# Query projection of a decoder layer as seven two-by-two block products per head pair, with the queries kept in DRAM

## The chip, the core and the metric

One core of one Trainium2 chip runs the whole kernel in one launch. The metric is the device time in microseconds (us) of that launch; lower is better. Between runs of one kernel it moves by some tenths of a per cent.

## What is computed

```python
x = x + linear_attention(layernorm(x), Wq, bq, Wo, M, z)     # 16 x 64 tokens, width 512
x = x + cross_attention(layernorm(x), ctx, Wq, Wk, Wv, Wo)
x = x + expert_mix(layernorm(x), router_weight, router_bias, expert_bias)

def cross_attention(latents, context, Wq, Wk, Wv, Wo):       # the part that changes
    hidden = concat([context, latents], axis=1)              # 128 keys per batch
    q = (latents @ Wq).reshape(b, 64, 4, 8, 128)             # 32 heads of 128
    k = (hidden @ Wk).reshape(b, 128, 4, 128)                # 4 key groups
    v = (hidden @ Wv).reshape(b, 128, 4, 128)
    attn = softmax(einsum('bqhgd,bkhd->bhgqk', q, k) / sqrt(128))
    return einsum('bhgqk,bkhd->bqhgd', attn, v).reshape(b, 64, 4096) @ Wo
```

All tensors are float32.

## The kernel before, in words

The 1024 tokens are eight tiles of 128 rows; a tile is two batches. A float32 product is made of three fp32r products: each operand is split into a high part (a copy by ScalarE, `high`, L874) and a low part (the difference, by VectorE, `low`, L1150), and `PARTS` names the three pairs (high, high), (high, low), (low, high). So a product over 512 input columns is 4 chunks times 3 parts, 12 matmuls of 128x512.

The program is five streams, one for each engine, in an order written out by hand and held together by semaphores. No scheduler moves anything.

1. Context values and keys, transposes of `x`, the memory branch (linear attention), then the values and keys of the latent rows (`values`, `keys`; 8 products each of 12 matmuls). Keys and values go to DRAM through four SBUF slots (`save_kv`, L912).
2. The queries of the first half of the tokens for key group 0: `queries` (L694) is 12 matmuls for one head and one half (512 tokens). Eight heads run ahead of the attention loop. ScalarE stores a query block scaled (`save_queries`, L890).
3. 32 attention steps, `step(g, t)` for key group g and tile t (n = 8g + t). On TensorE a step is: scores (8 small matmuls, one bank per batch), one query product for a later step (`next_queries(0)`), the output projection of the step before (`project`, 24 matmuls), the transposes of the probabilities (8), a second query product, and the product with the values (6 matmuls, L847, one half per batch). VectorE takes the row maxima (L1398), the scaling of the probabilities (L1406), the low parts of the values, at t = 0 the low parts of eight `Wo` heads (`wo_low`), adds the projection to `resid` (L1419), then makes the low parts of the transposed probabilities `pT` for which the value product waits, and of its result `oT`, for which the next projection waits. ScalarE has the exponentials and the high parts in the same order.
4. The last four steps (t = 4 to 7 of g = 3) have no query product, since all are made. From t = 2 of that group the steps carry the expert stage for the tiles that are done (`expert_norm`, `expert_max`, `expert_top`, `scale_expert`, `add_mix`), and a tail ends it.

GpSimd folds weights early and computes `rstd` (`root`, L467). SyncE issues the loads in order, each behind its wait (`step` in the sync stream, L411): keys, values, a 512 KB piece of `Wq` per head pair, and `Wo`.

Of the kernel before, what the change touches and what calls it, by code (L numbers as in the profile page):

```python
# [5 lines left out]
def decoder_layer(  # L6
# [68 lines left out]
    vals_dram = nc.dram_tensor("vals_dram", (2, NTOK, KV * P), F, kind="Internal").ap()  # L75

    ctx = ExitStack()
    with ctx:
# [7 lines left out]
        xnT = sb("xnT", [P, 2, KC, NTOK], R)  # L86
        regA = sb("regA", [P, 2, 4096], R)

        lower = ExitStack()
        rawk = sb("rawk", [P, 4096], F, lower)  # L90
        lower.close()
        oT = sb("oT", [P, 2, 2, GH, P], R)
        regC = sb("regC", [P, 2, 4096], R)


        resid = sb("resid", [P, NT, D])
        raw16 = sb("raw16", [P, 4096])
# [9 lines left out]
        rrow = sb("rrow", [P, 2, 4])  # L107


# [4 lines left out]
        qb = sb("qb", [P, 4 * P], F, first)  # L114
        wofold = sb("wofold", [P, 2, KC, P], F, first)
        wofT = sb("wofT", [P, 2, D], R, first)
        memT = sb("memT", [P, 2, P], R, first)
        mem = sb("mem", [P, MH // 2, P], F, first)
        xn = sb("xn", [P, 2, D], F, first)
        kvout = sb("kvout", [P, 2, D], F, first)  # L120
        x_stats = sb("x_stats", [P, NT, 6], F, first)
        x_meanvar = sb("x_meanvar", [P, NT, 2], F, first)
        x_vareps = sb("x_vareps", [P, NT], F, first)
        x_rstd = sb("x_rstd", [P, NT], F, first)
        first.close()


        second = ExitStack()
        qT = sb("qT", [P, 2, 8, GH, S], F, second)
        wq_raw = sb("wq_raw", [P, KC, 2 * P], F, second)  # L130
        k_ring = sb("k_ring", [P, 4, 2, P], F, second)
        v_raw = sb("v_raw", [P, 2, 2, P], F, second)
        v_ring = sb("v_ring", [P, 2, 2, 2, P], R, second)
        probs = sb("probs", [P, 2, 4, P], F, second)
        pT = sb("pT", [P, 2, 2, 4 * P], R, second)
        second.close()
# [4 lines left out]
        wq = regA[:, :, :].rearrange("p a (h k n) -> p a h k n", h=GH, k=KC)  # L141
        wkv1 = regB[:, :, :].rearrange("p a (w k n) -> p a w k n", w=2, k=KC)
        memwo = regB[:, :, :].rearrange("p a (m n) -> p a m n", m=MH)
        wqaT = regC[:, :, :].rearrange("p a (m k n) -> p a m k n", m=MH, k=KC)
        wkv2 = regC[:, :, :].rearrange("p a (w k n) -> p a w k n", w=2, k=KC)
        wo = regC[:, :, :].rearrange("p a (h n) -> p a h n", h=GH)
# [9 lines left out]
        kv_slots = (qneg[:, :], qb[:, :], kvout[:, 0, :], kvout[:, 1, :])  # L156
# [5 lines left out]
        def e_late(i):  # L162

            return qT[:, 0, i, :, :].rearrange("p h s -> p (h s)")
# [13 lines left out]
        e_both = regA[:, 0, 0:2 * D].rearrange("p (a n) -> p a n", a=2)  # L178
        e_wT = regA[:, 1, 0:2 * P].rearrange("p (r n) -> p r n", r=2)
        e_split = regA[:, 1, 2 * P:4 * P].rearrange("p (r n) -> p r n", r=2)  # L180
# [21 lines left out]
        kv_written = [sem(f"kv_written{i}") for i in range(4)]  # L202
# [21 lines left out]
        wq_hi = sem("wq_hi")  # L224
        wq_lo = sem("wq_lo")
# [6 lines left out]
        q_saved = sem("q_saved")  # L232
# [52 lines left out]
        mm_order += [("vlat", t) for t in range(NT)] + [("klat", i) for i in range(NT)] + [("xq", h) for h in range(GH)]  # L285
# [40 lines left out]
        def mix_bank(e):  # L326
            return bank[2] if e == 0 else bank[6]

        def y_bank(t):
            return bank[4] if t % 2 else bank[7]  # L330

# [7 lines left out]
        def _(sp):  # L339
# [42 lines left out]
            sp.dma_start(wo_raw, wo_rows[:, 0:GH, :]).then_inc(wo_loaded, 16)  # L382
            sp.wait_ge(rden_ready, 2 * NT)
            for w in range(2):
                load_wkv(w)
            sp.wait_ge(sig_lo, 2 * NT)
            for j in range(4):
                if j:
                    sp.wait_ge(wq_lo, j)
                sp.dma_start(wq_raw[:, :, :], wq_rows[:, :, 2 * j * P:(2 * j + 2) * P]).then_inc(wq_loaded, 16)  # L390

            for r in range(4):
                sp.wait_ge(kv_written[r], 16 * 8)
# [14 lines left out]
            for t in range(2):  # L408
                load_v(0, t)

            def step(g, t, last, first_step=False):  # L411

                n = 8 * g + t
                if not (last and t >= 5):
                    if not first_step:
                        sp.wait_ge(scores_done, 2 * n)
                    load_k(g + (t + 3) // 8, (t + 3) % 8)
                if not (last and t >= 6):
                    sp.wait_ge(v_lo, n + 1)
                    load_v(g + (t + 2) // 8, (t + 2) % 8)  # L420
                if last:
                    return
                if t == 1:
                    sp.wait_ge(wo_lo, 8 * g + 8)
                    sp.dma_start(wo_raw, wo_rows[:, bass.ds(8 * g + 8, GH), :]).then_inc(wo_loaded, 16)
                if 1 <= t <= 4:
                    j = t - 1
                    sp.wait_ge(wq_lo, 4 * g + 4 + j)
                    sp.dma_start(wq_raw[:, :, :],
                                 wq_rows[:, :, bass.ds((g + 1) * (GH * P) + 2 * j * P, 2 * P)])\  # L430
# [1057 lines left out]
```

## Time and profile before

| | |
|---|---|
| runs | 735.8, 737.59, 737.63 us; median 737.59 |
| the profiled execution's own time | 735.52 us |
| its span (first to last instruction) | 733.2 us |
| granted TensorE clock, mean | 0.992 |
| busy: TensorE matmul, VectorE, ScalarE, GpSimd | 717.1, 408.8, 354.9, 42.4 us |
| matmuls | 3658 |
| queues of the DMA engines | 56.98 MB, 78 GB/s over the span |

The span is what the rows below add up to; the profiled execution's own time is 2.3 us more. TensorE is busy 98% of the span, so its own rows tell the stages apart, and for each stage the question is which other engine would be late if TensorE had less to do.

### The profile page before, as it was taken

What the parts mean: (1) busy time and instruction counts of PE and PEld (TensorE: products, weight loads), DVE (VectorE), ACT (ScalarE), POOL (GpSimd) and SP (SyncE); (2) the same over time, 40 slices, a digit from 0 to 9 for tenths busy, and PEclk for the clock granted to TensorE, in tenths of its full rate; (3) what the DMA queues carried; (4) which work ended last, traced back from release to release, by engine and by line L of the source; (5) the groups of instructions that cost most, each with busy time, mean ns of one, the idle gap of its engine ahead of it and who ended that gap; (6) DMA issues with size and microseconds to landing.
All of it is one profiled execution on the core that took longest, in us unless ns stands there. A gap on an engine that the chain in (4) does not pass through costs nothing.

```text
span 733.2 us, 10766 instructions
## 1 busy us (share of the span) xinstructions
PE 717.1 (98%) x3658; PEld 598.9 (82%) x3658; DVE 408.8 (56%) x917; ACT 354.9 (48%) x1034; POOL 42.4 (6%) x41
## 2 busy tenths in 40 slices
PE   8999999998999999999999999999999999999996
PEld 7888788887888788888888888888888888888774
DVE  3764966767102545544565554464545446467886
ACT  4454744554324554444554454464544456444541
POOL 0186200000000000000000000000000000000000
PEclk9999999999999999999999999999999999999997
DMA  9888300004432231200051110013121001000101
GB/s 325 318 282 290 133 0 1 2 0 158 156 117 73 73 109 43 86 16 22 15 165 43 43 50 19 17 47 124 43 51 49 14 21 43 18 1 30 36 16 58
DMA packets 48626, 56.98 MB, mean 78 GB/s; under 512 B 3216, under 2 KB 29840, under 8 KB 48592
## 3 DMA queue, kind: packets, MB, share of 16 engines
q1 hardware_dynamic: 43984, 48.15, 20.3%
q10 hardware_dynamic: 4608, 8.39, 3.1%
q8 instruction: 20, 0.33, 0.2%
q14 instruction: 14, 0.11, 0.1%
HBM read 46.04 MB, written 10.49 MB: 77 GB/s over the span
## 4 chain that ended last, share of the span: by engine, by line
PE 88%; DVE 6%; issue 2%; ACT 2%; POOL 1%; POOLq 0%; DVEq 0%; ACTq 0%
PE bank L697 24%; PE bank L718 20%; PE bank L523 17%; PE bank L795 7%; PE bank L847 6%; PE bank L667 6%; PE bank L829 4%; PE bank L514 2%; PE bank L636 1%; DVE probs L1406 1%; PE bank L602 1%; PE bank L558 1%; DVE negmax L1398 1%; PE bank L756 1%; DVE oT L1150 1%
## 5 line engine op out<-in xcount | busy, mean ns | idle before, releaser
L697 PE MATMUL bank<-xnT,regA 128*128 128x512 f32 x768 | 190.4, 398 | 0.0
L718 PE MATMUL bank<-regC,oT 128*128 128x512 f32 x768 | 180.0, 390 | 1.4 <-DVE oT L1150 1.4
L718 PEld LDWEIGHTS bank<-regC,oT 128*128 128x128 f32 x768 | 143.8, 188 | 31.5 <-DVE oT L1150 1.8
L697 PEld LDWEIGHTS bank<-xnT,regA 128*128 128x128 f32 x768 | 140.2, 188 | 27.9
L1075 ACT ACTIVATE probs<-bank,negmax 128x128 f32<-128x128 f32 x256 | 89.8, 377 | 53.2 <-DVE negmax L1398 53.2
L1150 DVE TENSOR_TENSOR oT<-bank,oT 128x512 fp32r<-128x512 f32 x64 | 44.2, 691 | 73.1 <-ACT oT L874 72.9
L874 ACT CAST pT<-bank 128x512 fp32r<-128x512 f32 x64 | 34.9, 590 | 94.3 <-PE bank L829 94.0
L892 ACT ACTIVATE qT<-bank 128x512 f32<-128x512 f32 x64 | 39.3, 614 | 73.8 <-PE bank L697 73.8
L523 PE MATMUL bank<-regC,xnT 128*128 128x512 f32 x288 | 70.3, 396 | 0.0
L795 PEld LDWEIGHTS bank<-k_ring,qT 128*128 128x128 f32 x512 | 62.0, 191 | 3.8 <-ACT qT L892 1.1
L795 PE MATMUL bank<-k_ring,qT 128*128 128x128 f32 x512 | 62.4, 275 | 0.7 <-ACT qT L892 0.7
L523 PEld LDWEIGHTS bank<-regC,xnT 128*128 128x128 f32 x288 | 52.8, 188 | 10.6
L1419 DVE TENSOR_TENSOR resid<-resid,bank 128x512 f32<-128x512 f32 x31 | 21.3, 686 | 69.0 <-PE bank L718 69.0
L1075 ACT ACTIVATION_READ_ACCUMULATOR probs<-bank,negmax 128x1 f32 x256 | 55.5, 217 | 0.0
L847 PE MATMUL bank<-pT,v_ring 128*128 128x512 f32 x192 | 49.4, 392 | 0.0
L667 PE MATMUL bank<-regB,regA 128*128 128x512 f32 x192 | 48.8, 405 | 0.0
L1150 DVE TENSOR_TENSOR pT<-bank,pT 128x512 fp32r<-128x512 f32 x64 | 41.4, 685 | 10.3 <-ACT pT L874 10.1
L1406 DVE TENSOR_TENSOR probs<-probs,rrow 128x512 f32<-128x512 f32 x64 | 44.3, 692 | 2.2
L470 POOL TENSOR_TENSOR rstd<-vareps,neg_half 128x1 f32<-128x1 f32 x16 | 8.8, 550 | 633.9 <-DVE vareps L1163 633.9
L667 PEld LDWEIGHTS bank<-regB,regA 128*128 128x128 f32 x192 | 36.9, 194 | 8.7
L874 ACT CAST oT<-bank 128x512 fp32r<-128x512 f32 x64 | 37.5, 585 | 11.8 <-PE bank L847 5.9
L847 PEld LDWEIGHTS bank<-pT,v_ring 128*128 128x128 f32 x192 | 36.0, 188 | 8.2
(120 smaller groups left out, 795.9 us busy)
## 6 DMA issues: line engine op xcount, KB each, us to landing
raw<-in_L_attn_Wo SPq DMA_DIRECT2D x8, 1024.0 KB, 6.9
raw<-in_L_xattn_Wo SPq DMA_DIRECT2D x4, 2048.0 KB, 9.2
wq_raw<-in_L_xattn_Wq SPq DMA_DIRECT2D x16, 512.0 KB, 4.3
k_ring<-keys_dram SPq DMA_DIRECT2D x32, 128.0 KB, 2.3
v_raw<-vals_dram SPq DMA_DIRECT2D x64, 64.0 KB, 2.3
rawk<-in_L_xattn_Wv SPq DMA_DIRECT2D x4, 512.0 KB, 4.1
rawk<-in_L_xattn_Wk SPq DMA_DIRECT2D x4, 512.0 KB, 8.5
resid<-in_x SPq DMA_DIRECT2D x4, 512.0 KB, 11.5
```

The source lines that it names most:

```text
L523: last = nc.tensor.matmul(mm_bank(k)[:, :], left(a, c), right(b, c), start=i == 0, stop=i == len(terms) - 1)
L667: last = nc.tensor.matmul(y_bank(t)[:, :], sigT[:, a, m, (t % 4) * P:(t % 4 + 1) * P], memwo[:, b, m, :], start=m == 0 and i == 0, stop=m ...
L697: last = nc.tensor.matmul(k_bank[:, :], wq[:, a, head, c, :], xnT[:, b, c, half * HALF:(half + 1) * HALF], start=i == 0, stop=i == 3 * KC - 1)
L718: last = nc.tensor.matmul(bank[7][:, :], oT[:, parity, a, h, :], wo[:, b, h, :], start=h == 0 and i == 0, stop=h == GH - 1 and i == 2)
L795: last = nc.tensor.matmul(bank[bb][:, p * P:(p + 1) * P], qT[:, half, (2 * t + bb) % 8, 2 * p:2 * p + 2, :] .rearrange("p h s -> p (h s)") ...
L829: last = nc.tensor.transpose(bank[bb][:, p * P:(p + 1) * P], probs[:, bb, p, :], ident[:, :])
L847: last = nc.tensor.matmul(bank[4 + bb][:, :], v_ring[:, t % 2, bb, a, :], pT[:, bb, b, :], start=i == 0, stop=i == 2)
L874: return nc.scalar.copy(dst, src)
L892: nc.scalar.mul(qT[:, half, :, head, :], k_bank[:, :].rearrange("p (b s) -> p b s", b=8), SCALE)\
L1075: last = nc.scalar.activation(probs[:, bb, p, :], bank[bb][:, p * P:(p + 1) * P], ACT.Exp, bias=negmax[:, bb, p:p + 1], accum_out=rowsum[: ...
L1150: return nc.vector.tensor_tensor(dst, src, high.bitcast(F), ALU.subtract)
L1406: nc.vector.tensor_tensor(probs[:, bb, :, :], probs[:, bb, :, :], rrow[:, bb, :].unsqueeze(2).broadcast_to([P, 4, P]), ALU.mult).then_inc( ...
```

## The change

**Seven products.** For a pair of heads the weight is a two-by-two block matrix (two halves of the 512 input columns, two heads), the normalised tokens are one too (two input halves, two token halves), and the Winograd form of Strassen's scheme makes the four query blocks of seven block products instead of eight. A block product (`pair_product`) has 256 input columns, 2 chunks times 3 parts, 6 matmuls. There are 16 pairs: 16 x 7 x 6 = 672 matmuls where there were 64 x 12 = 768.

- Sums of token blocks (T1 to T4) once: eight VectorE operations of 1024 columns, and their high and low parts.
- Per pair, sums of weight blocks: GpSimd's `form_sums`, four operations of 256 columns, which start when VectorE has made the pair's first low part (`direct_low`); then high and low parts (`summed_high`, `summed_low`: one of 256 columns and two of 512). The buffer of raw weights is one pair deep; `load_pair(p + 2)` waits for the last low part of pair p + 1.
- Per pair, seven VectorE sums of 512 columns out of PSUM (`sum_u2` to `sum_12`) and one ScalarE copy (`copy_1`).
- The queries go to DRAM (two stores of 512 KB a pair) and come back, 512 KB a step. Their scale moves into the keys.
- Four whole pairs and two products of a fifth run ahead of the loop (`LEAD = 4`); in the loop each step has three or four products. All 16 pairs are done in step 22. From step 23 on, `project` runs six heads before the transposes of the probabilities and two after them.
- SBUF is laid out anew: three slots for keys and values instead of four, `wo` in another region, one `oT` buffer instead of two. In the last group `scale_expert` and `add_mix` move by a step. `memory_query(15)` moves one step up.

```diff
+            X, Y, Z = bank[2], bank[3], bank[6]
+            def pair_product(p, k_bank, i, right):
+                for j, (c, (a, b)) in enumerate((c, ab) for c in range(2) for ab in PARTS):
+                    last = nc.tensor.matmul(k_bank[:, :], forms[:, p[1], a, i, c, :], right(b)[:, c, :],
+                                            start=j == 0, stop=j == 5)
+                last.then_inc(q_done, 1)
...
+            for p in range(LEAD + 1):
+                pair = (p, p % 2)
+                product_1(pair)
...
+                product_6(pair)
+                if p == LEAD:
+                    break
+                product_2(pair)
...
+                product_7(pair)
...
+                product_4(pair)
+                product_5(pair)
+                product_3(pair)
...
+                early = range(GH) if pair else range(GH - 2)
                 if not first_step:
                     if t == 0:
-                        project(g - 1, 7, 1, True)
+                        project(g - 1, 7, True, early)
                     else:
-                        project(g, t - 1, (t - 1) % 2, False)
+                        project(g, t - 1, False, early)
...
+                else:
+                    project(g - (t == 0), (t - 1) % 8, t == 0, range(GH - 2, GH))
                 pe.wait_ge(v_lo, n + 1)
```

```diff
+            def load_pair(p):
+                sp.wait_ge(form_lo, 4 * p)
+                sp.dma_start(wq_raw[:, :, :], wq_rows[:, :, bass.ds(p * (2 * P), 2 * P)]).then_inc(wq_loaded, 16)
...
+            def form_sums(p):
+                pool.wait_ge(form_lo, 4 * p + 1)
+                nc.gpsimd.tensor_tensor(diff[:, :, :], raw_part(0, 0), raw_part(0, 1), ALU.subtract)\
+                    .then_inc(form_summed, 1)
...
+            for p in range(LEAD + 1):
+                if p:
+                    direct_low(p + 1, (p + 1) % 2)
+                sum_u2(p)
+                if p < LEAD:
+                    sum_11(p)
+                summed_low(p + 1, (p + 1) % 2)
+                if p < LEAD:
+                    sum_u3(p)
+                for h in range(2 * p, min(2 * p + 2, GH)):
+                    wo_low(0, h)
...
+                if p < LEAD:
+                    sum_21(p)
+                    sum_22(p)
+                    sum_u4(p)
+                    sum_12(p)
```

The order of VectorE ahead of the loop, for one head pair (`u`, `m` are partial sums, `forms` the split weights, `qbuf` the staged queries). Before, the whole stage of eight heads:

```order
L1150 TENSOR_TENSOR regA<-wq_raw,regA 128x1024 x4
L1150 TENSOR_TENSOR regC<-raw,regC 128x512 x6
L1150 TENSOR_TENSOR v_ring<-v_raw,v_ring 128x2x128
L1150 TENSOR_TENSOR regC<-raw,regC 128x512 x2
```

and now one of the four pairs:

```order
L1341 TENSOR_TENSOR forms<-wq_raw,forms 128x512
L1544 TENSOR_TENSOR u<-m,bank 128x512
L1544 TENSOR_TENSOR qbuf<-m,bank 128x8x64
L1341 TENSOR_TENSOR forms<-diff,forms 128x256
L1341 TENSOR_TENSOR forms<-wq_raw,forms 128x512 x2
L1544 TENSOR_TENSOR u<-u,bank 128x512
L1341 TENSOR_TENSOR regA<-raw,regA 128x512 x2
L1544 TENSOR_TENSOR qbuf<-u,bank 128x8x64 x2
L1544 TENSOR_TENSOR u<-u,bank 128x512
L1544 TENSOR_TENSOR qbuf<-u,bank 128x8x64
```

Where VectorE had thirteen operations for eight heads it has thirteen for each pair, and the three `forms` rows behind the first wait for GpSimd.

TensorE in a late step of the last group (the step with the expert stage and no query product). Before:

```order
L795 MATMUL bank<-k_ring,qT 128x128 x8
L718 MATMUL bank<-regC,oT 128x512 x24
L744 MATMUL bank<-ident,raw 128x128 x4
L764 MATMUL bank<-ident,regA 128x128
L829 MATMUL bank<-ident,probs 128x128 x8
L756 MATMUL bank<-raw 128x64 x4
L777 MATMUL bank<-regA 128x512 x2
L847 MATMUL bank<-pT,v_ring 128x512 x6
```

and now:

```order
L946 MATMUL bank<-k_ring,qbuf 128x128 x8
L877 MATMUL bank<-regA,oT 128x512 x18
L898 MATMUL bank<-ident,raw 128x128 x4
L918 MATMUL bank<-ident,forms 128x128
L973 MATMUL bank<-ident,probs 128x128 x8
L910 MATMUL bank<-raw 128x64 x4
L928 MATMUL bank<-forms 128x512 x2
L877 MATMUL bank<-regA,oT 128x512 x6
L998 MATMUL bank<-pT,v_ring 128x512 x6
```

The projection's last six matmuls now stand between the transposes of the probabilities and the product with the values.

VectorE in the same step now, from the scaling of the probabilities on:

```order
L1728 TENSOR_TENSOR probs<-probs,rrow 128x512
L1341 TENSOR_TENSOR v_ring<-v_raw,v_ring 128x2x128
L1703 TENSOR_TENSOR raw<-raw,bank 128x512
L1748 TENSOR_TENSOR resid<-resid,bank 128x512
L1341 TENSOR_TENSOR pT<-bank,pT 128x512 x2
```

The sum into `resid`, which waits for the whole projection, still stands ahead of the two low parts of `pT`.

## Rows read from the trace of the kernel before

**Rows 1.** The page: busy time by engine, and the chain's shares by engine

```profile
PE 717.1 (98%) x3658; PEld 598.9 (82%) x3658; DVE 408.8 (56%) x917; ACT 354.9 (48%) x1034; POOL 42.4 (6%) x41
PE 88%; DVE 6%; issue 2%; ACT 2%; POOL 1%; POOLq 0%; DVEq 0%; ACTq 0%
```

**Rows 2.** Timeline of PE, latent keys to step 1: start us, us, engine, line, op, tiles, shape

```profile
199.37 21.92 PE L523 MATMUL bank<-xnT,regC 128*128 128x512 f32 x96
221.13 21.92 PE L697 MATMUL bank<-xnT,regA 128*128 128x512 f32 x96
243.74 2.05 PE L795 MATMUL bank<-k_ring,qT 128*128 128x128 f32 x16 [0.69 <-ACT qT L892]
...
254.21 1.95 PE L795 MATMUL bank<-k_ring,qT 128*128 128x128 f32 x16
```

**Rows 3.** Timeline of PE, one step of the loop (n = 2)

```profile
269.22 1.95 PE L795 MATMUL bank<-k_ring,qT 128*128 128x128 f32 x16
270.92 3.02 PE L697 MATMUL bank<-xnT,regA 128*128 128x512 f32 x12
273.77 5.61 PE L718 MATMUL bank<-regC,oT 128*128 128x512 f32 x24
279.22 1.03 PE L829 MATMUL bank<-ident,probs 128*128 128x128 f32 x8
280.01 3.00 PE L697 MATMUL bank<-xnT,regA 128*128 128x512 f32 x12
282.85 1.54 PE L847 MATMUL bank<-pT,v_ring 128*128 128x512 f32 x6
```

**Rows 4.** Timeline of DVE, the step n = 8 (t = 0, g = 1)

```profile
360.72 1.28 DVE L1398 TENSOR_REDUCE negmax<-bank 128x4 f32<-128x512 f32 x2
...
364.66 0.69 DVE L1406 TENSOR_TENSOR probs<-probs,rrow 128x512 f32<-128x512 f32 x1
...
365.75 5.10 DVE L1150 TENSOR_TENSOR regC<-raw,regC 128x512 fp32r<-128x512 f32 x8
370.76 0.68 DVE L1419 TENSOR_TENSOR resid<-resid,bank 128x512 f32<-128x512 f32 x1
371.36 1.28 DVE L1150 TENSOR_TENSOR pT<-bank,pT 128x512 fp32r<-128x512 f32 x2
```

**Rows 5.** Timeline of ACT, the same step

```profile
365.04 5.08 ACT L874 CAST regC<-raw 128x512 fp32r<-128x512 f32 x8
```

**Rows 6.** Timelines of PE and DVE, the step n = 29 (no query product)

```profile
675.79 1.95 PE L795 MATMUL bank<-k_ring,qT 128*128 128x128 f32 x16
677.49 5.73 PE L718 MATMUL bank<-regC,oT 128*128 128x512 f32 x24
...
684.87 0.68 DVE L1419 TENSOR_TENSOR resid<-resid,bank 128x512 f32<-128x512 f32 x1
685.47 1.28 DVE L1150 TENSOR_TENSOR pT<-bank,pT 128x512 fp32r<-128x512 f32 x2
...
687.91 1.95 PE L795 MATMUL bank<-k_ring,qT 128*128 128x128 f32 x16
```

**Rows 7.** Timelines of POOL and DVE, GpSimd sums and VectorE beside them

```profile
49.25 1.35 POOL L486 TENSOR_TENSOR wofold<-raw 128x512 f32<-128x512 f32 x1
...
72.02 0.69 DVE L1273 SCALAR_TENSOR_TENSOR sig<-qb,qneg 128x512 f32<-128x512 f32 x1 [1.42 <-ACT qneg L987]
...
75.18 2.41 POOL L481 TENSOR_TENSOR raw<-raw 128x1024 f32<-128x1024 f32 x1 [1.33 <-PE bank L592]
...
76.44 1.70 DVE L1273 SCALAR_TENSOR_TENSOR sig<-qb,qneg 128x512 f32<-128x512 f32 x1 [0.50 <-ACT qneg L987]
```

**Rows 8.** The page, DMA issues: tile<-tensor, count, KB each, us to landing

```profile
wq_raw<-in_L_xattn_Wq SPq DMA_DIRECT2D x16, 512.0 KB, 4.3
...
rawk<-in_L_xattn_Wk SPq DMA_DIRECT2D x4, 512.0 KB, 8.5
```

**Rows 9.** Timeline of DVE, the tail

```profile
723.19 0.74 DVE L1383 SCALAR_TENSOR_TENSOR raw<-raw,wq_raw,resid 128x512 f32<-128x512 f32 x1
```

More of the change, by code:

```diff
@@ L385, in _ @@
                 load_wkv(w)
[L386 to L393, printed above, removed]
+            load_pair(1)
+            for r in range(3):
+                sp.wait_ge(kv_written[r], kv_count(r, 32))
             def load_k(g, t):
@@ L409, in _ @@
                 load_v(0, t)
+            for p in range(LEAD):
+                load_pair(p + 2)
+                store_pair(0, p, p)
+            sp.wait_ge(q_stored[0], 16 * LEAD)
+            load_pair(LEAD + 2)
             def step(g, t, last, first_step=False):
@@ L416, in step @@
                         sp.wait_ge(scores_done, 2 * n)
+                    if t == 7:
+                        for f in range(2):
+                            sp.wait_ge(q_stored[f], 64 * g + 128)
                     load_k(g + (t + 3) // 8, (t + 3) % 8)
+                if not (last and t == 7):
+                    if last and t >= 5:
+                        sp.wait_ge(scores_done, 2 * n)
+                    load_q(g + (t + 1) // 8, (t + 1) % 8)
                 if not (last and t >= 6):
@@ L437, in _ @@
                 step(g + 1, 0, False)
+            for t in range(1, NT):
+                step(2, t, False)
+            step(3, 0, False)
             def store(t):
@@ L687, in _ @@
                 pe.wait_ge(tr_used, tr("latent", t) + 1)
-                values(mm("vlat", t), wkv2, xnT, t)
+                values(mm("vlat", t), wkv2, xn_cols, t)
             pe.wait_ge(wkv_lo, 4 * KC)
             for i in range(NT):
-                keys(mm("klat", i), wkv2, xnT, i // KV, i % KV)
-            def queries(k_bank, head, half, done):
-                for i, (c, (a, b)) in enumerate((c, ab) for c in range(KC) for ab in PARTS):
-                    last = nc.tensor.matmul(k_bank[:, :], wq[:, a, head, c, :],
-                                            xnT[:, b, c, half * HALF:(half + 1) * HALF],
-                                            start=i == 0, stop=i == 3 * KC - 1)
-                last.then_inc(done, 1)
@@ L856, in _ @@
             for t in range(1, NT):
+                step(2, t, False)
+            step(3, 0, False)
+            for t in range(1, NT):
                 step(KV - 1, t, True)
-            project(KV - 1, NT - 1, 1, False)
+            project(KV - 1, NT - 1, False)
             expert_transposes(NT - 2)
@@ L1126, in _ @@
                 step(g + 1, 0, False)
+            for t in range(1, NT):
+                step(2, t, False)
+            step(3, 0, False)
             for t in range(1, NT):
@@ new lines, in sum_into, with staged, by_batch, sum_u2 @@
+            def sum_into(dst, left, k_bank):
+                nc.vector.tensor_tensor(dst, left, k_bank, ALU.add).then_inc(q_summed, 1)
+            def staged(half, head):
+                return q_stage[:, half, :, head, :]
+            def by_batch(rows):
+                return rows[:, :].rearrange("p (b s) -> p b s", b=8)
+            def sum_u2(p):
+                dve.wait_ge(q_done, 7 * p + 2)
+                dve.wait_ge(q_copied, p + 1)
+                if follows(p, 1):
+                    dve.wait_ge(q_summed, 7 * p)
+                sum_into(u2[:, :], m1[:, :], bank[3][:, :])
@@ L1447, in _ @@
             for t in range(1, NT):
+                step(2, t, False)
+            step(3, 0, False)
+            for t in range(1, NT):
                 step(KV - 1, t, True)
+            scale_expert(NT - 4)
+            add_mix(NT - 4)
+            scale_expert(NT - 3)
             dve.wait_ge(proj_done, KV * NT)
```

607 lines of the change are left out of this document (414 added, 193 removed).

## The prediction

> **What bounds the kernel now.** I read the page first: TensorE is busy 717 of 733 us and holds 88% of the chain that ended last [rows 1], so its timeline is the kernel. The reader should see four stretches in it. (1) Up to 221.13 us: context, memory branch, latent values and keys. (2) 221.13 to 254.21: eight head products and step 0, 33.1 us [rows 2]. (3) Steps that start exactly 15.01 us apart (254.21, 269.22, and so on, 22 of them from n = 1 to the start of n = 23 at 584.4) with no gap: scores 1.70, query product 2.85, projection 5.45, transposes 0.79, query product 2.84, values 1.38 [rows 2, 3]. (4) The last group, in which a step without query product takes 12.12 us [rows 6]. A matmul of 128x512 costs (221.13 - 199.37) / 96 = 0.2267 us [rows 2], a block product of six 1.36, a pair of heads 9.5.
>
> **What is taken away.** 96 matmuls x 0.2267 = 21.8 us, all of them on TensorE, all on the path. The rest of this text asks where TensorE gets something to do in their place, or has to wait.
>
> **Ahead of the loop and step 0.** TensorE now has 30 products here (40.8 us) where it had 16 (21.8). VectorE's independent operations of 512 columns follow each other at 0.64 us (5.10 / 8) [rows 4], ScalarE's too (5.08 / 8) [rows 5]. Three chains run through a pair's turn, counted from the start of its `direct_low`:
> - The weights' chain: low part 0.7; GpSimd's four sums; ScalarE's high part 0.6; last low part 0.7; load of the next pair 4.3 [rows 8]; high part 0.6. GpSimd takes 1.35 us for 512 columns and 2.41 for 1024 [rows 7], so 0.8 for 256 by a straight line (estimate); four with their hand-overs are 3.4.
> - The lock: a VectorE operation with both inputs in SBUF took 1.70 us instead of 0.69 while a GpSimd sum ran, and ended 0.55 us after that sum did [rows 7]: it had waited for it. `forms` low parts are of that kind, the sums out of PSUM are not. Two low parts (0.4 and 0.7) fall between the four sums, so the chain is about 0.8 to 1.1 longer. The Trainium skill (SBUF — State Buffer, "SBUF: two separate sides") says the same as a rule: the shared ports are an exclusive lock against a VectorE operation with two SBUF inputs, held for the whole instruction. The trace agrees with its 1.01 us; without the rule the forecast below would be 3.5 us lower.
> - Together: last low part at 6.4, load landed at 10.7, next `direct_low` at 11.5.
> - VectorE's own work in the turn, thirteen operations, is about 8 us, but four of them stand behind the last low part and the third product waits for one: 9.0, so TensorE ends the pair at 10.4.
>
> So a pair's turn is 11.5 us against TensorE's 9.5. Pair 0 has its weights early but VectorE comes to it 4.8 us late, from the low parts of T3 and T4 (1.2 each, twice the 512-column price), and ends it at 12.75. Three turns more: 47.25. TensorE starts the scores of step 0 at 48.9; VectorE is then still on the forms of pair 5 until 53.0, and takes the row maxima only after them, then two sums that wait for products; the probabilities are ready at 56.6 and 57.5, and step 0 ends at 62.0, where TensorE alone would have needed 40.8 + 10.7 = 51.5. Against the 33.1 of before this is **+28.9**, 10.5 of it waiting. Bounds: TensorE's own pace (+18.4), and a landing of 8.5 us instead of 4.3 in each of three turns, as loads of the same size had elsewhere (+41.5) [rows 8]; I take 4.3, the row of this very buffer.
>
> **Steps 1 to 22.** Odd steps have four products as before had two of twelve matmuls: 15.0. Even steps have three: 13.65. In a t = 0 step VectorE has one more sum ahead of the eight `Wo` low parts, behind which the `resid` sum and `pT` stand; the first `pT` low part ended 12.7 us into that step and TensorE wanted it at 13.6 [rows 3, 4]. Now it ends at 13.35 and is wanted at 12.25: 1.15 us in each of two steps. 11 x 15.0 + 11 x 13.65 + 2.3 = 317.6, where 22 x 15.01 = 330.2: **-12.6**. VectorE gets 4.3 us more work in an odd step (to about 11.5 of 15) and 2.6 in an even one; the late forms end near 10.3, and the `pT` low parts have 2 us of room.
>
> **Steps 23 to 31.** No filler is left. A step without one is 9.3 us of TensorE, and the projection ends with its last two heads after the transposes. VectorE's order then decides: the `resid` sum waits for the whole projection, and `pT` stands behind it. Today `resid` and both `pT` parts follow one another at 0.6 us and are done before the values' product [rows 6]. Now: projection ends at 8.0 in the step, `resid` 8.05, first `pT` part ready at 9.35, second at 9.95, values 9.4 to 10.75. A step takes 10.7 instead of 9.3. With the expert stage (t from 3): row maxima 3.6, probabilities 6.6 and 7.5, transposes to 7.9, router 8.8, mix 9.35, two heads 10.85, `resid` and `pT` 12.2, end 13.55, where it was 12.12 [rows 6]. At n = 24 the eight `Wo` low parts come on top: they end 11.5 us into the step, `resid` and the `pT` parts follow to 12.7 and 13.3 [rows 4], and nothing on TensorE covers them any more: 14.1. Sum: 10.7 (n = 23), 14.1, 11.1 (router transposes), 12.1, 5 x 13.55 = 115.8. Before, the same nine steps ended at 675.79 + 3 x 12.12 = 712.1 and took 712.1 - 584.4 = 127.7: **-12.0**; the filler's absence alone would have given more, 1.4 a step and 4.8 at n = 24 are lost, 16 in all.
>
> **Tail and start.** Two expert scalings of 0.74 leave the chain of the tail [rows 9]: **-1.3** (bounds -1.5 and 0). With three slots the first `Relu` of the memory branch waits for the last key's write: 0 to 1.2, I take **+0.5**. Query loads: 512 KB a step, a step ahead of use, and stores: hidden by 13 us of step against 4.3 of landing; only before n = 24 do store and load follow each other (8.6 plus a key load, of 10.7).
>
> Sum: 28.9 - 12.6 - 12.0 - 1.3 + 0.5 = +3.5 us on the span of 733.2. Its execution took 735.52, the median of the runs is 737.59, 2.1 above it; against the median the forecast is **741**.
>
> **Rivals.**
> - *The lead runs at TensorE's pace* (faster). If GpSimd's sums and the loads hide, the lead and step 0 lose 1 instead of 10.5: 731.5. For it: DMA queues are nearly idle there, and I took one median landing. Against: the buffer is one pair deep, so a load can't start before the last low part; even with landing at 3 us the turn is 10.2. It decides where the turn falls below 9.5. Chance 0.19; a half-way case, 736 to 737, has 0.2.
> - *The loop's VectorE becomes late* (slower). If the lock stretches the probabilities' scaling and the forms so far that `pT` misses its turn, each odd step grows. GpSimd works 3.4 us in each, beside two scalings and three low parts with both inputs in SBUF. The price is 1 us for each collision: 11 us, 752. It decides where the last form ends later than 12.3 in the odd step. Against: 2 us of room, worked out above. Chance 0.12.
> - *Queries come back late*: stores of 1 MB a pair and loads in one queue behind 2 MB of `Wo`. It would cost some us in steps t = 1 and 2 and before each group, three times 3: 750. Chance 0.05, with the former.
>
> **The numbers.** A difference of less than 0.3% (2.2 us) can't be told from none here. Forecast 741, chance 0.44, its own range 738 to 746. Faster (under 735.4): the first rival and a little of the half-way case, 0.27. Same: the rest of that case and the lower edge of the forecast, 0.22. Slower: 0.51. The range leaves out the outer half of each rival: 730 to 750.
>
> **What would show it.** Right: turns of 11 to 12 us between the first products of pairs 1 to 4, with TensorE waiting for `forms` or VectorE's sums; step starts alternately 15.0 and 13.6 apart; in steps 23 to 31 gaps ahead of the values' product that end with `pT` behind `resid`; n = 24 about 14 us. Wrong: turns of 9.5, gapless late steps, or gaps in the odd steps of the loop.

## The result and the profile after

The changed kernel took **743.6 us** (median of 4 runs, 742.4 to 744.5) against 737.6 before: a ratio of 1.008 with an interval of 1.006 to 1.010, slower by 6.0 us. The profiled execution took 744.54 with a span of 742.7, the longest of the four; its span is 9.5 us above that of before, so the stretches below add up to more than the medians differ by.

| stretch (us) | before | forecast | after |
|---|---|---|---|
| start of the latent keys | 199.4 | +0.5 | 202.4 (+3.0) |
| end of the latent keys to step 1 | 33.1 | 62.0 | 58.5 |
| steps 1 to 22 | 330.2 | 317.6 | 315.8 |
| steps 23 to 31 | 127.7 | 115.8 | 123.05 |
| tail | 21.1 | 19.8 | 21.1 |
| sum of the differences | | +3.5 | +9.4 |

The page of the changed kernel, busy time and chain (before: [rows 1]). TensorE is on 79% of the chain instead of 88%; VectorE and "issue" have 3 points more each, the DMA 2 and GpSimd 1. "Issue" is time for which the profile shows no engine or transfer that was waited for.

```profile
PE 700.6 (94%) x3562; PEld 582.4 (78%) x3562; DVE 513.9 (69%) x1089; ACT 350.4 (47%) x1042; POOL 98.9 (13%) x105
...
PE 79%; DVE 9%; issue 5%; DMA 2%; ACT 2%; POOL 2%; SPq 0%; POOLq 0%; DVEq 0%; ACTq 0%
```

The timeline of TensorE after, the lead from its first product to step 1 (before: [rows 2]). The rows of 12 matmuls with a wait are a pair's third product and the next pair's first.

```profile
225.05 1.63 PE L808 MATMUL bank<-xnT,forms 128*128 128x512 f32 x6 [0.73 <-ACT qb L1096]
...
234.13 3.03 PE L808 MATMUL bank<-xnT,forms 128*128 128x512 f32 x12 [0.64 <-DVE qbuf L1544]
...
244.61 3.01 PE L808 MATMUL bank<-xnT,forms 128*128 128x512 f32 x12 [0.64 <-DVE qbuf L1544]
...
255.06 3.02 PE L808 MATMUL bank<-xnT,forms 128*128 128x512 f32 x12 [0.65 <-DVE qbuf L1544]
...
265.86 3.06 PE L808 MATMUL bank<-xnT,forms 128*128 128x512 f32 x12 [0.98 <-DVE qbuf L1544]
268.75 1.52 PE L808 MATMUL bank<-regC,forms 128*128 128x512 f32 x6
270.11 1.95 PE L946 MATMUL bank<-k_ring,qbuf 128*128 128x128 f32 x16
...
282.75 1.95 PE L946 MATMUL bank<-k_ring,qbuf 128*128 128x128 f32 x16
```

Turns of 10.48, 10.45 and 10.80 us, each with one wait for `sum_21` (in the third a low part of the values, 0.42 us, stands ahead of it too). VectorE in one of those turns, from the low parts of the S blocks on (L1341 `forms`): the two `Wo` lows (`regA`) stand between `sum_u3` and `sum_21`, which is the first of the two sums at 243.87.

```profile
240.86 1.29 DVE L1341 TENSOR_TENSOR forms<-wq_raw,forms 128x512 fp32r<-128x512 f32 x2
242.07 0.68 DVE L1544 TENSOR_TENSOR u<-u,bank 128x512 f32<-128x512 f32 x1
242.66 1.29 DVE L1341 TENSOR_TENSOR regA<-raw,regA 128x512 fp32r<-128x512 f32 x2
243.87 1.28 DVE L1544 TENSOR_TENSOR qbuf<-u,bank 128x512 f32<-128x512 f32 x2
```

The loop is as forecast: odd steps 14.95, even ones 13.58, the two t = 0 steps 14.58, with no gap on TensorE but one of 0.73 ahead of the values' product in each t = 0 step. Then the late steps. TensorE at n = 24 and 25, and below it at n = 29 with VectorE's rows (before: [rows 6]); L877 is the projection, L998 the values' product.

```profile
616.41 1.63 PE L877 MATMUL bank<-regA,oT 128*128 128x512 f32 x6
622.16 2.90 PE L998 MATMUL bank<-pT,v_ring 128*128 128x512 f32 x6 [4.12 <-issue]
624.86 2.94 PE L946 MATMUL bank<-k_ring,qbuf 128*128 128x128 f32 x16
...
684.95 0.66 PE L898 MATMUL bank<-ident,raw 128*128 128x128 f32 x4 [0.36 <-DVE raw L1363]
...
688.43 1.55 PE L877 MATMUL bank<-regA,oT 128*128 128x512 f32 x6
691.41 1.63 PE L998 MATMUL bank<-pT,v_ring 128*128 128x512 f32 x6 [1.43 <-issue]
```

```profile
690.02 0.69 DVE L1748 TENSOR_TENSOR resid<-resid,bank 128x512 f32<-128x512 f32 x1 [2.57 <-PE bank L877]
690.62 1.28 DVE L1341 TENSOR_TENSOR pT<-bank,pT 128x512 fp32r<-128x512 f32 x2
```

The two heads end, `resid` starts, both `pT` lows follow; the product starts when the first of them is done. At n = 24 VectorE's eight `Wo` lows stand ahead of all three:

```profile
615.96 4.90 DVE L1341 TENSOR_TENSOR regA<-raw,regA 128x512 fp32r<-128x512 f32 x8
620.78 0.68 DVE L1748 TENSOR_TENSOR resid<-resid,bank 128x512 f32<-128x512 f32 x1
621.38 1.28 DVE L1341 TENSOR_TENSOR pT<-bank,pT 128x512 fp32r<-128x512 f32 x2
```

There the product took 2.90 us for 1.63. The stretches around it, PE busy in the second column and the granted clock behind POOL's busy time:

```profile
613.00:619.00 6.00, 5.04 (x27) 3.91 (x25) 5.04 (x11) 6.00 (x20) 0.00 (x0) 1.00 0.42 124
619.00:622.00 3.00, 0.00 (x0) 0.00 (x0) 3.00 (x7) 1.19 (x3) 0.00 (x0) 0.68 0.00 0
622.00:628.00 6.00, 5.84 (x24) 5.26 (x25) 2.90 (x6) 1.64 (x5) 0.00 (x0) 0.59 0.26 71
```

In the 4.12 us without a matmul the clock fell from 2.4 to 1.2 GHz. Microsecond by microsecond the granted clock is 1.00 from 619 to 620, 0.55 in the next, 0.50 and 0.53 up to 627 and 1.00 behind that: about 7 us at the lower level, two of them still in the gap.

### The profile page after: what moved, and what is told of

Same layout as the page of the kernel before. It is cut to its first block, busy times and chain, and to the rows that moved or that the text cites. A ratio compares the mean times of both kernels' runs of the same rounds, so it can differ in the third digit from the quotient of the medians.

```text
span 742.7 us, 10999 instructions
## 1 busy us (share of the span) xinstructions
PE 700.6 (94%) x3562; PEld 582.4 (78%) x3562; DVE 513.9 (69%) x1089; ACT 350.4 (47%) x1042; POOL 98.9 (13%) x105
## 4 chain that ended last, share of the span: by engine, by line
PE 79%; DVE 9%; issue 5%; DMA 2%; ACT 2%; POOL 2%; SPq 0%; POOLq 0%; DVEq 0%; ACTq 0%
PE bank L877 20%; PE bank L808 18%; PE bank L632 14%; PE bank L946 6%; PE bank L998 6%; PE bank L778 5%; PE bank L973 4%; PE bank L623 1%; DMA raw<-in_L_attn_Wo 1%; DVE probs L1728 1%; PE bank L745 1%; DVE negmax L1710 1%; PE bank L711 1%; DVE forms L1341 1%; PE bank L667 1%
## 5 line engine op out<-in xcount | busy, mean ns | idle before, releaser
L877 PE MATMUL bank<-regA,oT 128*128 128x512 f32 x768 | 182.6, 391 | 1.4 <-DVE oT L1341 1.4
L877 PEld LDWEIGHTS bank<-regA,oT 128*128 128x128 f32 x768 | 143.1, 188 | 31.2 <-DVE oT L1341 1.8
L808 PE MATMUL bank<-xnT,forms 128*128 128x512 f32 x384 | 97.2, 397 | 3.6 <-DVE qbuf L1544 2.9
L808 PEld LDWEIGHTS bank<-xnT,forms 128*128 128x128 f32 x384 | 70.0, 188 | 19.1 <-DVE qbuf L1544 4.6
L808 PE MATMUL bank<-regC,forms 128*128 128x512 f32 x288 | 74.9, 398 | 0.7 <-DVE qbuf L1544 0.7
L998 PE MATMUL bank<-pT,v_ring 128*128 128x512 f32 x192 | 51.1, 403 | 17.0 <-issue 17.0
L946 PEld LDWEIGHTS bank<-k_ring,qbuf 128*128 128x128 f32 x512 | 63.2, 194 | 2.7
L946 PE MATMUL bank<-k_ring,qbuf 128*128 128x128 f32 x512 | 63.2, 277 | 0.0
L808 PEld LDWEIGHTS bank<-regC,forms 128*128 128x128 f32 x288 | 52.3, 188 | 10.8 <-DVE qbuf L1544 1.1
L998 PEld LDWEIGHTS bank<-pT,v_ring 128*128 128x128 f32 x192 | 36.0, 192 | 28.4 <-issue 21.4
L1341 DVE TENSOR_TENSOR oT<-bank,oT 128x512 fp32r<-128x512 f32 x64 | 43.7, 691 | 17.7 <-ACT oT L1028 17.7
L632 PEld LDWEIGHTS bank<-regC,xnT 128*128 128x128 f32 x256 | 47.9, 190 | 9.6
L584 POOL TENSOR_TENSOR diff<-wq_raw 128x256 f32<-128x256 f32 x16 | 11.8, 736 | 306.6 <-DVE forms L1341 306.6
```

The lines of the kernel that those rows point to most:

```text
L632: last = nc.tensor.matmul(mm_bank(k)[:, :], left(a, c), right(b, c), start=i == 0, stop=i == len(terms) - 1)
L808: last = nc.tensor.matmul(k_bank[:, :], forms[:, p[1], a, i, c, :], right(b)[:, c, :], start=j == 0, stop=j == 5)
L877: last = nc.tensor.matmul(bank[7][:, :], oT[:, a, h, :], wo[:, b, h, :], start=h == 0 and i == 0, stop=h == GH - 1 and i == 2)
L946: last = nc.tensor.matmul(bank[bb][:, p * P:(p + 1) * P], q_ring[:, t % 2, p, bb, :, :].rearrange("p h s -> p (h s)"), k_ring[:, t % 4, :, ...
L998: last = nc.tensor.matmul(bank[4 + bb][:, :], v_ring[:, t % 2, bb, a, :], pT[:, bb, b, :], start=i == 0, stop=i == 2)
L1341: return nc.vector.tensor_tensor(dst, src, high.bitcast(F), ALU.subtract)
```

## Experiments

Each ran beside the kernel before on the same chip; the rows come from four chips, on which the medians of before were 736.4 to 737.9, so a microsecond between two rows says little and the ratios are safer. Times are medians.

| run | us | ratio to before |
|---|---|---|
| sum behind `pT` | 728.9 | 0.988 [0.986, 0.991] |
| heads together | 727.9 | 0.988 [0.985, 0.990] |
| the first, and `Wo` copies spread | 729.1 | 0.989 [0.987, 0.991] |
| write slots turned | 743.9 | 1.009 [1.006, 1.013] |
| `Wo` lows early in the lead | 744.6 | 1.009 [1.005, 1.013] |
| small sums | 742.9 | 1.007 [1.004, 1.009] |
| `Wo` lows early, small sums | 738.5 | 1.001 [0.999, 1.003] |
| small folds | 742.3 | 1.006 [1.004, 1.008] |
| small folds, slots turned | 739.4 | 1.001 [1.000, 1.003] |
| late steps rearranged | 720.7 | 0.977 [0.974, 0.979] |
| the same, slots turned | 720.2 | 0.977 [0.975, 0.980] |

### The late steps

**Sum behind `pT`.**

```diff
-if not first_step: add_projection()      # waits for proj_done
+if p is not None and not first_step: add_projection()
 for bb in range(2):                      # the two pT lows
...
+if p is None: add_projection()
```

> Only the order on VectorE in the steps 23 to 31 differs from the changed kernel: the `resid` sum, which waits for the whole projection, stands behind the two `pT` lows instead of ahead of them. Theory (the sum is what the values product waits for): the 1.43 us of idle TensorE ahead of the values product goes in each of the steps 23 and 25 to 31, and 0.6 in step 24, where the eight `Wo` lows still stand ahead; 8 x 1.4 + 0.6 = 11.8, so 732 against 743.6, steps 27 to 31 about 12.9 each instead of 14.3. Rival (the values product waits for ScalarE's `pT` highs or for the values, and VectorE only happens to be late): the idle time stays near 1.4 a step and the time within 1 us of 743.6.

Measured 728.9, 14.7 us under the changed kernel. (Its profile is of the slowest of the four executions, 735.11 us; that one lost its time at the start, see below, and not in the late steps.) The same place, n = 29:

```profile
684.02 1.55 PE L877 MATMUL bank<-regA,oT 128*128 128x512 f32 x6
685.41 1.52 PE L998 MATMUL bank<-pT,v_ring 128*128 128x512 f32 x6
```

No gap. The steps in us, from one step's scores to the next's:

| n | 23 | 24 | 25 | 26 | 27 | 28 to 30 |
|---|---|---|---|---|---|---|
| changed | 11.19 | 15.14 | 12.80 | 12.61 | 13.93 | 14.3 |
| sum behind `pT` | 9.50 | 13.57 | 11.42 | 10.92 | 12.70 | 12.65 |
| heads together | 10.76 | 15.13 | 12.30 | 11.27 | 11.62 | 11.7 |
| and `Wo` spread | 9.51 | 10.27 | 14.89 | 10.94 | 12.68 | 12.65 |
| all three | 9.50 | 10.30 | 10.89 | 11.05 | 12.11 | 11.6 |

The gap was worth 1.65 to 1.7 at n = 23, 26 and 28 to 30 where it stood printed as 1.43, since a row's end is modelled and the gap is measured from it: 688.43 + 6 x 0.2267 = 689.79, and the product began at 691.41, 1.62 later. At n = 27 it was worth 1.2. At n = 24 the product began 0.6 sooner in the step, as expected; the rest of that step's 1.57 is the clock, which fell later, so that the product took 1.95 instead of 2.90 and the scores of n = 25 3.29 instead of 2.94. The nine steps together lost 14.3 us where 11.8 were expected. The theory holds and the rival falls.

**Heads together.**

```diff
-early = range(GH) if pair else range(GH - 2)
+early = range(GH)
...
-    else:
-        project(g - (t == 0), (t - 1) % 8, t == 0, range(GH - 2, GH))
```

> The other half of the same edit is undone: in the steps 23 to 31 all eight heads of the projection run ahead of the transposes, the `resid` sum stays ahead of the `pT` lows. Theory (order of the sum, not the split as such): the sum no longer waits, but nothing of TensorE's lies between the transposes and the values product where there is no expert stage, so steps 24 to 26 come out within 0.5 of the changed kernel, steps 27 to 31 save 0.7 to 1.0 each because the expert products now fill in; 3 to 5 us in all, 739 to 741. Rival (the split of the projection is the whole loss): 1.4 in each of nine steps, 731. Rival (the split is a gain in itself): slower than 743.6 by 3 to 8.

Measured 727.9, a gain of 15.7: over three times what I expected. For n = 24 and 25 I was right (nothing, 0.5), for n = 26 not (1.3 instead of at most 0.5), and for the expert steps wrong: 2.3 at n = 27 and 2.65 in those behind it instead of 0.7 to 1.0. The time alone would fit the rival that the split is the whole loss (731), but not its 1.4 in every step. Step n = 30 of this kernel:

```profile
684.03 5.70 PE L877 MATMUL bank<-regA,oT 128*128 128x512 f32 x24
689.57 0.60 PE L898 MATMUL bank<-ident,raw 128*128 128x128 f32 x4
690.01 0.27 PE L918 MATMUL bank<-ident,forms 128*128 128x128 f32 x1
690.12 1.04 PE L973 MATMUL bank<-ident,probs 128*128 128x128 f32 x8
691.11 1.08 PE L910 MATMUL bank<-raw 128*128 128x64 f32 x8
691.99 0.71 PE L928 MATMUL bank<-forms 128*128 128x512 f32 x2
692.57 1.63 PE L996 MATMUL bank<-pT,v_ring 128*128 128x512 f32 x6
```

Besides the gap before the values' product, the waits of 0.36 for the normalised rows (L1363) and 0.16 for the probabilities are gone: the two heads' 1.36 us cover the chain row maxima, exponentials, normalised rows. So an expert step wants the whole projection early. A step without expert products wants two heads late: at n = 23 this kernel takes 10.76 and the one before 9.50, and its remaining gap of 1.01 is not the sum's, which ended at 605.99, but that of the `pT` copies, for which VectorE waited until 606.36. One edit of the change, split by heads with the sum left in place, had a cost on each side.

**`Wo` copies of n = 24 spread**, on top of the first run: on VectorE three lows ahead of the `pT` lows, two behind, one behind the `oT` lows, two behind the next row maxima; ScalarE likewise.

```diff
-    for h in range(GH): wo_low(g, h)
+    for h in range(3 if last_wo else GH): wo_low(g, h)
...
+    if last_wo: wo_low(g, 3); wo_low(g, 4)        # behind pT
...
+    if last_wo: wo_low(g, 5)                      # behind oT
+    if last_group and t == 1: wo_low(g, 6); wo_low(g, 7)
```

> The order of the kernel before this one in the same set (the sum behind the `pT` lows), and in step 24 alone the eight copies of `Wo` spread: three highs and lows ahead of the `pT` copies, two behind them, three behind the `oT` copies (the last two lows behind the next negated maxima). Theory (step 24 is held by VectorE's eight `Wo` lows, and the lower clock of steps 24 and 25 comes from the 4.12 us that TensorE idled there): step 24 goes from about 14.5 to 10.5 and step 25 loses another 1 because its scores run at the full clock; 5 to 6 us below the kernel with the sum moved alone, about 726. Rival (the clock drop has another cause): the granted clock between 619 and 628 stays near 0.6 and the gain is 3 to 4.

Step 24 fell to 10.27, as expected, yet the time did not move: step 25 rose by 3.5. TensorE there:

```profile
629.25 0.46 PE L889 MATMUL bank<-ident,raw 64*128 64x64 f32 x4 [2.27 <-DMA raw<-in_L_ffn_expert_bias]
629.65 2.93 PE L877 MATMUL bank<-regA,oT 128*128 128x512 f32 x6
```

The load of the router's rows goes to the buffer of the raw `Wo` and waits for its eighth low part, which was now late; it landed 5 us after it. The gap came back one step on, and a low clock with it (2.93 for 1.63). In step 24 itself the drop is gone: with a gap of 0.53 the product took 1.61 and the scores behind it 1.95, and the granted clock is 1.00 from 618 to 624. So the rival (another cause, with a clock near 0.6) falls, though the gain that went with it did not come.

**Late steps rearranged**: sum behind `pT`, `Wo` spread, whole projection early from n = 27, and the router's transposes behind the values' product.

```diff
+whole = pair is not None or (last_group and t >= 3)
+early = range(GH) if whole else range(GH - 2)
...
-if last_group and t == 1: router_transposes()     # ahead of the late heads
...
+if last_group and t == 1: router_transposes()     # behind the values' product
```

> The steps 23 to 31 as the runs so far suggest: the `resid` sum behind the `pT` lows; the projection of all heads ahead of the transposes in the steps 27 to 31 and split as in the change in 23 to 26; the `Wo` copies of step 24 spread; the router's transposes behind the values product of step 25, so that the product does not wait for the load of the router's rows, which the spread copies of `Wo` delay. Nothing is left out of the computation. Theory: 9.5, 10.3, 11.4, 10.9 for the steps 23 to 26 and 11.7 for 27 to 31, that is 100.6 against 123.05 of the changed kernel and about 109 with the sum moved alone; 720 to 723. Rival (a wait given back somewhere else, as the 2.27 us for the router's load in step 25 was): 724 to 727.

Measured 720.7, steps 23 to 31 in 100.2 us (100.6 expected, 123.05 in the change). Step 24:

```profile
614.09 1.62 PE L877 MATMUL bank<-regA,oT 128*128 128x512 f32 x6
616.24 1.63 PE L997 MATMUL bank<-pT,v_ring 128*128 128x512 f32 x6 [0.53 <-issue]
617.71 1.95 PE L946 MATMUL bank<-k_ring,qbuf 128*128 128x128 f32 x16
```

As in the run before, with a gap of 0.53 for 4.12 no matmul here is slow, and now step 25 has no gap either. This kernel computes the whole layer and beats the kernel before by 17 us and the changed one by 23.

### The lead

**`Wo` lows early.**

```diff
     direct_low(p + 1, (p + 1) % 2)
+    for h in range(2 * p - 2, 2 * p): wo_low(0, h)
 sum_u2(p)
...
-for h in range(2 * p, min(2 * p + 2, GH)): wo_low(0, h)
```

> In the lead, the two `Wo` lows of a turn stand at the head of the next turn, behind its direct low, where VectorE idles 1.34 us, instead of ahead of `sum_21`. Theory (the turn of 10.45 is one TensorE's 9.5 plus the 0.64 that product 3 waits for `sum_21`, which stands behind two Wo lows of 1.29): turns of 9.8, four of them, 2.5 us, 741.1. Rival, the prediction's own (the weights' chain of a pair sets the turn): turns stay at 10.4 to 10.5 and the time at 743.6.

**Small sums.** The four sums of `form_sums` on columns 0 to 3 of each block.

> GpSimd's four sums of a pair of heads work on 4 of 128 columns of each block, with the same waits; the weights' sums are wrong for the rest, so the queries are. It leaves out nearly all time of GpSimd and of its hold on VectorE. Prediction's theory (the sums stand in the chain that sets the turn, 4 x 0.8, and hold VectorE off for 3.5 us of the lead): turns of 9.5 to 9.8, 5 to 7 us less. Present theory (neither is on the path, since VectorE waits for TensorE while GpSimd sums; only step 0 and little in the loop): turns stay at 10.3 to 10.5, step 0 saves 0.5 to 1, steps 1 to 22 nothing over 0.5; 742.3 to 743.3.

**Both.**

> Both edits of the lead at once: the two `Wo` lows at the head of a turn and GpSimd's four sums on 4 of 128 columns (the queries are wrong beyond those). Each alone left the turns at 10.4 to 11.0. Theory (with the lows moved, the lead is held by the weights' chain of a pair, load 4.3, highs, lows and four sums, and by VectorE's operations that GpSimd holds off): with the sums short, about 1.8 us leave that chain and no VectorE operation is held, so the turns fall to TensorE's 9.5 to 9.8, and step 0 is under 12.2; queries' lead 2.5 to 3.5 us shorter than in either alone. Rival (something else holds the turn, VectorE's own order): turns stay above 10.3.

| us | changed | lows early | small sums | both |
|---|---|---|---|---|
| turns | 10.5, 10.5, 10.8 | 10.5, 11.0, 10.8 | 10.5, 10.5, 10.8 | 9.5, 9.6, 9.5 |
| first product to step 0 | 45.1 | 44.8 | 45.1 | 41.1 |
| step 0 | 12.6 | 15.0 | 11.7 | 12.0 |

Neither edit alone shortens the turns; together they give 4.0 us in the lead and 0.6 in step 0. The small sums did what the present theory expected, step 0 included, and both edits a little more than the 2.5 to 3.5 expected. Of "lows early" I expected 9.8, and missed. ScalarE's first high part of a pair says why, first in the changed kernel, then with the lows early:

```profile
246.35 0.62 ACT L1028 CAST forms<-wq_raw 128x512 fp32r<-128x512 f32 x1 [1.36 <-PE bank L808]
```

```profile
245.36 0.62 ACT L1028 CAST forms<-wq_raw 128x512 fp32r<-128x512 f32 x1 [2.41 <-DMA wq_raw<-in_L_xattn_Wq]
```

In the change it waits for products; with the lows moved it waits for the load, so the weights' chain had taken over. The two were level before: the load was issued at 242.18, and with the 4.2 us of the load in the second run it landed at 246.4, when the product was done too. And that chain had grown, because the lows now ran beside GpSimd's sums. VectorE and GpSimd with the lows early:

```profile
246.62 1.83 DVE L1341 TENSOR_TENSOR regA<-raw,regA 128x512 fp32r<-128x512 f32 x2
...
250.08 2.06 DVE L1341 TENSOR_TENSOR forms<-wq_raw,forms 128x512 fp32r<-128x512 f32 x2
```

```profile
246.79 1.12 POOL L584 TENSOR_TENSOR diff<-wq_raw 128x256 f32<-128x256 f32 x1 [7.04 <-DVE forms L1341]
247.87 1.19 POOL L586 TENSOR_TENSOR wq_raw<-wq_raw 128x256 f32<-128x256 f32 x1
```

Pairs of operations that took 1.29 took 1.83 and 2.06, and sums of 0.74 took 1.12 and 1.19. VectorE had idled there waiting for a product of TensorE, and it was just then that GpSimd was at work; filling the place made both slower. Step 0 grew for the same reason, from 12.6 to 15.0: the last low part of the pair's forms came 1.29 us late, TensorE idled 2.21 us, and the clock fell behind that (0.72 and 0.62 from 275 to 280).

### The start

**Slots turned**: the last key leaves from `kvout`, not from the buffer that the first `Relu` writes.

```diff
-kv_slots = (qneg[:, :], qb[:, :], kvout[:, :])
+kv_slots = (kvout[:, :], qb[:, :], qneg[:, :])
...
```

The waits for the three writes move with the names.

> Only the names of the three write slots change places, so that the last context key leaves from the `kvout` slot, the one before from `qneg`, the one before that from `qb`; VectorE waits for the last key's write only ahead of its first use of `kvout`, in the second memory step. Theory (the start's loss is the wait of the first query's additions and Relu for the last key's write, with a fall of TensorE's clock behind it): the memory queries start 2 to 3 us earlier relative to the keys, no PEclk under 0.97 from 66 to 90, the latent keys start at 199.5 to 200.5 instead of 202.4; 741.3 against 743.6. Rival (the fold's load, or the waits for `wofT`, cost it): the latent keys still start at 202 or later, 743.6.

**Small folds.** GpSimd folds 4 of 128 columns.

> GpSimd folds only 4 of 128 columns of each `Wo` slice of the memory part, the rest is set to zero once at the start; the memory output is wrong for it. Nothing else differs from the changed kernel: the first Relu and the first additions still wait for the last keys' writes. Theory (the memory part's start has two holds, the writes of the keys and GpSimd's hold on VectorE, where the sum into `sig` took 1.46 and 1.45 us for 0.69 and up to 2.37 in another run): `sig` takes 0.69, the second wait for `wofT` shrinks, latent keys at 200.0 to 201.5 instead of 202.4 (other profiled runs of the same code had 201.2 to 203.3). Rival (the writes alone): latent keys at 201.2 or later.

**Small folds, slots turned.**

> The same, and the write slots turned as in the run before on them, so that neither the key's write nor GpSimd is in the way at the memory part's start. Theory (two holds one behind the other, each hiding the other): latent keys at 198.0 to 199.5, under the 199.37 of the kernel before; 3 us below the changed kernel, where either edit alone gives 1 or nothing. Rival (something else costs the start): latent keys at 201 or later here too.

The start of the latent keys: 202.40 in the change, 201.29 with the slots turned, 201.16 with small folds, **197.25** with both. Each is one profile, and eight profiles whose code up to here is that of the change start them between 200.59 and 207.29 (median 201.7). Some of that comes before this place, so I count from TensorE's first product of the memory queries: 134.5 us in the change, 132.8 to 139.1 in the eight (median 134.0), 134.3 with the slots turned, 134.4 with small folds, and 130.5 with both, below all eight and below the 132.5 of the kernel before. So neither edit alone gains anything that can be told, and both gain some 3.5. The times agree: 743.9 and 742.3 alone, 739.4 with both. Of the slots alone I had expected 741.3, and missed; their rival (202 or later) missed too. The small folds' start fell on the border of theory and rival and decides nothing by itself. The changed kernel's wait for the write, on ScalarE:

```profile
73.59 0.63 ACT L1166 ACTIVATE qneg<-qb 128x512 f32<-128x512 f32 x1 [4.85 <-DMA keys_dram<-qneg]
```

With the slots turned this `Relu` starts 2.6 us sooner (1.7 counted from its product), but VectorE's next operations are held, as GpSimd's rows below them show:

```profile
72.28 2.37 DVE L1477 SCALAR_TENSOR_TENSOR sig<-qb,qneg 128x512 f32<-128x512 f32 x1 [1.56 <-ACT qneg L1168]
...
76.92 2.25 DVE L1469 TENSOR_SCALAR rden<-rden 128x4 f32<-128x4 f32 x1
```

```profile
71.72 2.38 POOL L568 TENSOR_TENSOR raw<-raw 128x1024 f32<-128x1024 f32 x1 [0.46 <-DMA raw<-in_L_attn_Wo]
...
76.61 2.52 POOL L568 TENSOR_TENSOR raw<-raw 128x1024 f32<-128x1024 f32 x1 [0.84 <-DMA raw<-in_L_attn_Wo]
```

2.37 us for 0.69, and 2.25 for 0.17. One hold took the other's place. Where they meet may depend on when the loads of `Wo` land; that is not shown. The latest of the eight starts, 207.29 in the profile of the sum behind `pT`, had a granted clock of 0.50 from 84 to 90.

**Late steps and slots turned.**

> The late steps rearranged, as in the best kernel so far (720.7), and the write slots turned. Theory (the key's write and GpSimd's hold on VectorE stand one behind the other at the memory part's start, so removing the write alone exposes the hold): within 1.5 us of 720.7, latent keys at 200.5 to 202.0, with a `sig` operation of over 1.2 us in the place of the wait for the write. Rival (the slots are worth 3 to 5 us, as with the small folds): 716 to 718, latent keys at 198.

Measured 720.2 with latent keys at 200.85, and `sig` took 2.08 and 1.86. As expected: turning the slots gains nothing that can be told while the folds stay.

## Why the prediction was right, and where not

Slower was the likeliest of the three outcomes (0.51), and 743.6, slower by 0.8%, lies within 730 to 750, 2.6 from the 741 forecast. That it came so near is in part luck. By stretches of the profiled execution the lead was 3.5 us shorter than forecast and the loop 1.8; the start, the late steps and the tail were 2.5, 7.2 and 1.3 longer. So errors of 11 us one way and 5 the other leave about 6, and the medians, which differ by 3.5 less than the two spans, hide more than half of that.

- **Saved matmuls, steps 1 to 22: right.** -14.4 against -12.6; the t = 0 steps cost 1.0 each for 1.15 forecast, and `pT` kept its room. The rivals of a late VectorE and of late queries fall; small sums leave every step of the loop unchanged to 0.03.
- **Lead and step 0: +25.4 instead of +28.9.** The term mis-sized is the weights' chain, 11.5 us a turn; the sign that I had named, turns of 11 to 12, did not show. The three turns were 2.8 us shorter than forecast in sum, pair 0 another 1.2 and step 0 0.5, and 0.9 of that went to a wait ahead of the first product which the sum had at nothing. From the start of `direct_low` (236.53) to the end of the last low part (242.15) it took 5.6 instead of 6.4, as no VectorE operation with two SBUF inputs ran beside a GpSimd sum: the lock's 0.8 to 1.1 a turn was not there. A load of 4.3 and a high part of 0.6 bring it to 10.5, level with the other figure that I had given, VectorE's own work ending the pair at 10.4. I took the larger of two near bounds; the runs show that they were level, so that each hid what removing the other would have saved. All that short GpSimd sums gave back by themselves stands in step 0 (0.95).
- **The lead at TensorE's pace: not what happened.** It does exist, at 9.5 a turn, where both holds are gone.
- **Start: +3.0 instead of +0.5.** I bounded the wait for the key's write by 1.2. The first `Relu` started 5.6 us after its query's product did, where it had been 3.8, so it cost 1.8 (0.9 to 1.8 in the eight profiles with this code); GpSimd's hold on `sig` (1.46 for 0.69) came on top, and after the 3.18 us that TensorE idled in all its clock fell. Another 1.1 us stood there before this place: TensorE had waited 1.76 us at 42.11 for a fold that waited for its load of `Wo`, which the change had not touched. This stretch is one profile on each side, and the eight would give +1.2 to +7.9. My rows showed an operation held by GpSimd in this very place [rows 7], and I used them only for the lead.
- **Steps 23 to 31: 123.05 instead of 115.8.** The mechanism was right (the sum waits for the whole projection, the `pT` lows stand behind it), and the first run proves it. Three sizes were off. From the end of the projection to the start of the product it takes 1.6 to 1.7 us where I had 1.35, since the sum starts 0.2 us behind the projection, and the product itself takes 1.47; that is 0.4 to 0.5 in every step but n = 24. In the expert steps (14.3 for 13.55) I did not see that an early part without two heads uncovers the normalised rows and the probabilities, printed as 0.36 and 0.16. And I had no term for the clock: it cost 1.3 in the product of n = 24, which is the whole of 15.1 for 14.1, and 1.0 in the scores of n = 25. That last cost is not steady: n = 25 takes 11.9 to 13.4 us in the profiles in which the late steps are those of the change.
- **Tail: 0 instead of -1.3.** The scaling at [rows 9] did move out of the chain. But the scaling for the last tile but one now stands behind the last router choice, and the last mix waits 1.07 us for what follows it. This is read from the trace; no run tried it.

## What to carry over

Before an instruction is moved into an engine's idle time, look at what the *other* engine on its port does then; and before a wait is removed, work out the second-longest chain through the same point, since here, in the lead and at the start, of two near-equal bounds each hid the gain of removing the other. Where a filler disappears from a step, go through every wait that it covered, upstream of it too, and check the order on the engine behind: a sum that nobody needs soon must not stand ahead of a copy that the next product waits for. Here that order alone decided between 0.8% slower and 1.2% faster.

## What the hardware showed beyond that

- GpSimd and VectorE hold each other off, in both directions: `sig` took 0.69 to 2.37 us, a GpSimd sum of 256 columns 0.74 to 1.19. The held `sig` ended 0.55 us after GpSimd's fold did, in the change (76.38 and 75.83) and with the slots turned (74.65 and 74.10), so it had waited for the end of that instruction. An operation with a single SBUF input was held as well: the `TENSOR_SCALAR` of four columns ended at 79.17, within 0.05 us of GpSimd's fold. The Trainium skill (SBUF — State Buffer, "SBUF: two separate sides") names two kinds of VectorE operation that need the shared pair, those with two SBUF inputs and those in a two-port mode; that this one ran in such a mode would fit, and no row shows it.
- A gap on TensorE can cost more than itself. In the 4.12 us at n = 24 the granted clock fell to 0.50 and stayed there for about 7 us, and 2.3 us were lost on top. The length of the gap alone does not tell: after one of 1.96 us at the start of the late steps' run the granted clock was 0.50 from 78 to 80, and after one of 3.00 us at the same place, with the `Wo` lows early, it stayed at 1.00 up to 90. Nor do the first matmuls behind a gap: in the run with small folds the three behind 3.31 us were fast (0.94 us), and of the next twelve, which took 4.58 us for 2.89, most were not.
